# A decoder kernel's routing stage: two row buffers, counts from tile sums, batched transposes and wide rank products

**Trace summary.** How to read it: one execution, slowest core, us unless ns; L and a number is a source line. 1 busy time by engine, 2 the same in 40 slices (tenths; PEclk the granted TensorE clock), 3 DMA queues, 4 the chain that set the end, 5 groups by cost and what they waited for, 6 DMA issues and landing times. The chain is left out here.

```text
span 5369.5 us, 52573 instructions
## 1 busy us (share of the span) xinstructions
PE 4346.1 (81%) x14017; PEld 2218.7 (41%) x14032; DVE 2890.1 (54%) x4215; ACT 1877.5 (35%) x3170; POOL 1548.1 (29%) x1188
## 2 busy tenths in 40 slices
PE   7997434567778677769998998999994689999996
PEld 3443212222223222324654554554553455555553
DVE  7873388569497694856535535545534542222222
ACT  3432256344342442424534534534521012222221
POOL 0100000069194691940000000000000266666663
PEclk9998767789899898989999999999995699999998
DMA  2113401210200102012000000000003048888866
GB/s 95 55 47 127 151 8 39 88 63 0 87 0 24 63 0 87 0 55 85 1 34 22 1 32 24 1 32 16 1 1 142 0 122 194 201 202 195 201 134 158
DMA packets 169146, 374.26 MB, mean 70 GB/s; under 512 B 12560, under 2 KB 48016, under 8 KB 161680
## 3 DMA queue, kind: packets, MB, share of 16 engines
q1 hardware_dynamic: 125968, 271.54, 14.8%
q0 software_dynamic: 43008, 100.69, 9.7%
HBM read 274.66 MB, written 97.52 MB: 69 GB/s over the span
## 5 line engine op out<-in xcount | busy, mean ns | idle before, releaser
L1330 PE MATMUL ps<-mb_ring,ident 128*128 128x512 f32 x1024 | 542.5, 678 | 320.6 <-POOL mb_ring L1219 280.5
L1979 POOL TENSOR_SCALAR rt_at_row<-rt_count,rt_slot_row 128x128 f32<-128x128 f32 x128 | 82.9, 666 | 1917.2 <-DVE rt_entry L2218 1916.7
L1210 POOL TENSOR_TENSOR mb_ring<-mb_u,mb_bcs 128x2048 f32<-128x2048 f32 x128 | 578.1, 4519 | 30.8 <-PE ps L1330 30.1
L2473 PE MATMUL ps<-sp_w_gu,sp_xgT 128*128 x1536 | 529.8, 488 | 1.6 <-ACT sp_xgT L2424 0.8
L1330 PEld LDWEIGHTS ps<-mb_ring,ident 128*128 128x128 f32 x1024 | 208.9, 214 | 651.9 <-POOL mb_ring L1219 303.9
L1270 ACT ACTIVATE ps<-mb_dt,mb_neg_a 128x511 f32<-128x511 f32 x512 | 329.5, 681 | 325.3 <-DVE ps L1367 233.8
L1580 ACT ACTIVATE ca_prob<-ps,ca_ntop,ca_q_scale 128x640 f32<-128x640 f32 (+3 forms) x256 | 267.6, 1045 | 417.5 <-DVE ca_ntop L1790 335.9
L1703 PE MATMUL ps<-ca_pT,ca_v 128*128 128x512 f32 (+3 forms) x1024 | 410.9, 526 | 0.6 <-ACT ca_pT L1591 0.5
L1367 DVE TENSOR_TENSOR_SCAN ps<-ps,mb_ring 128x1024 f32<-128x1024 f32 x160 | 367.4, 2296 | 58.6 <-ACT ps L1270 53.1
L2491 PE MATMUL ps<-sp_w_d,sp_hidT 96*128 x768 | 361.2, 593 | 0.0
L2402 POOL DMA_INDIRECT out_rows<-sp_y,sp_out_idx x192 | 308.2, 1605 | 177.7 <-POOL sp_out_idx L2396 160.2
(11 more groups left out here) (394 smaller groups left out, 7400.9 us busy)
## 6 DMA issues: line engine op xcount, KB each, us to landing
sp_w_gu<-in_guT SPq DMA_DIRECT2D x64, 768.0 KB, 6.8
mb_bcs<-bc_rows SPq DMA_DIRECT2D x32, 1024.0 KB, 11.6
sp_w_d<-in_downT SPq DMA_DIRECT2D x64, 384.0 KB, 8.7
ctx_kv<-tm_kv SPq DMA_DIRECT2D x32, 256.0 KB, 2.1
mb_ring<-residual SPq DMA_DIRECT2D x8, 1024.0 KB, 5.8
sp_parts<-out_rows SPq DMA_DIRECT2D x8, 1024.0 KB, 7.4
tm_x_rows<-in_x SPq DMA_DIRECT2D x4, 1024.0 KB, 5.4
tm_ctxT<-in_ctxT SPq DMA_DIRECT2D x4, 1024.0 KB, 5.8
```

The costliest lines, as they stand in the source:

```text
L1210: pool.tensor_tensor(ring[:, s:s + 2, :, :].rearrange("p s n t -> p (s n) t"), u[:, d % 2, :].rearrange("p (a t) -> p a t", a=1).to_broadc ...
L1330: last = pe.matmul(ps[:, d % 2, :], ident, slot(k)[:, i, :], start=(j == 0 and i == 0), stop=(j == PU - 1 and i == 1))
L2473: last = pe.matmul(ps[:, 2 + s % 2, 0:2 * FI], xgT[:, s % 2, c, :], w_gu[:, w * HC + c, :], start=(c == 0), stop=(c == HC - 1))
```

**Timings so far.**

| | us |
|---|---|
| median of three runs | 5374.09 (5373.04 to 5377.51) |
| the profiled execution | 5371.34 |
| its span | 5369.5 |
| PE busy in the span | 4346.1 |
| DVE busy | 2890.1 |
| ACT busy | 1877.5 |
| POOL busy | 1548.1 |

**Computes.**

```python
logits = x @ gate_weight.T                       # x: layer-normed rows, 2048 x 512
probs = softmax(logits)
top_val, top_idx = lax.top_k(probs, 8)
top_val = top_val / clip(top_val.sum(-1, keepdims=True), 1e-12)
sim = sim.at[diag, diag].set(1.0)
primary_mask = zeros(64, bool).at[top_idx[:, :4].reshape(-1)].set(True)
secondary_mask = zeros(64, bool).at[top_idx[:, 4:].reshape(-1)].set(True)
cand = where(primary_mask[None, :], sim, -inf)
replace = secondary_mask & ~primary_mask & (max(cand, -1) >= 0.5)
mapping = where(replace, argmax(cand, -1), arange(64))
rerouted = mapping[top_idx]; rerouted[:, :4] = top_idx[:, :4]
order = argsort(rerouted.reshape(-1)); tok = order // 8
gu = ragged_dot(x[tok], gate_up_proj.T, group_sizes)
y = ragged_dot(silu(gate) * up, down_proj.T, group_sizes)
out = zeros_like(x).at[tok].add(y * w[:, None])
```

**Patch.**

`route` gets a second buffer `xn1` for the normalised rows, used in turns, each with a semaphore for its store; the loops over batches on TensorE, VectorE and SyncE are unrolled. The gate's load is issued ahead of the load of x's other rows and has its own semaphore, and TensorE waits for the remaining constants only ahead of the ranks. The sums `chosen` are reduced four tiles at a time; two more reductions add them over all 16 tiles (`summed`), and the counts are products of those sums. The transposes of `chosen` and `place` go four to a PSUM bank with one copy a bank, those of `chosen` ahead of the wait for `to`, and the 16 products follow together. The ranks are four products of 512 columns.

```diff
+        xn = [ln.xn, st.sb("xn1", [P, TT, H])]
...
-        turned_sb = st.sb("turned_sb", [NE, 2, P])
+        turned_sb = st.sb("turned_sb", [NE, NT, P])
+        summed = st.sb("summed", [P, 2, NE])
...
             sp.dma_start(x[:, 0:TT, :], tiles_of_x[:, 0:TT]).then_inc(x_in_s, 16)
+            sp.dma_start(gateT[:, :, :], dram["gateT"].rearrange("(c p) e -> p c e", p=P)).then_inc(gate_in, 16)
             sp.dma_start(x[:, TT:, :], tiles_of_x[:, TT:]).then_inc(x_rest_in, 16)
-            sp.dma_start(gateT[:, :, :], dram["gateT"].rearrange("(c p) e -> p c e", p=P)).then_inc(const_in, 16)
...
-            with sp.Fori(0, B) as b:
+            for b in range(B):
                 sp.wait_ge(ln.xn_ready, 1 + b + 1)
-                sp.dma_start(rows_of(xn_rows[0:B * T], b), ln.xn[:, :, :]).then_inc(xn_out, 16)
+                sp.dma_start(rows_of(xn_rows[0:B * T], b), xn[b % 2][:, :, :]).then_inc(xn_out[b % 2], 16)
...
+            def take_turned(k):
+                g = k % (NT // 4)
+                act.wait_ge(later_turned, 1 + k + 1)
+                act.activation(turned_sb[:, 4 * g:4 * g + 4, :],
+                               ps[0:NE, k % 2, :].rearrange("p (a s) -> p a s", a=4), ACT.Copy).then_inc(later_moved, 1)
+
+            for k in range(NT // 4):
+                take_turned(k)
             act.wait_ge(to_turned, 2)
             act.activation(toT[:, :], ps[0:NE, 0, 0:NE], ACT.Copy).then_inc(to_moved, 1)
-            for k in range(2 * NT):
-                act.wait_ge(later_turned, 1 + k + 1)
-                if k >= 2:
-                    act.wait_ge(sent, 1 + k - 1)
-                act.activation(turned_sb[:, k % 2, :], ps[0:NE, k % 2, 0:P], ACT.Copy).then_inc(later_moved, 1)
+            for k in range(NT // 4):
+                take_turned(NT // 4 + k)
...
-            pe.wait_ge(const_in, 1 + 16 * 7)
             every_logit = ps[:, 2:4, :].rearrange("p a n -> p (a n)")
-            with pe.Fori(0, B) as b:
-                ln.tensor(pe, b)
+            for b in range(B):
+                pe.wait_ge(ln.xn_ready, 1 + b + 1)
+                for c in range(HC):
+                    pe.wait_ge(ln.xT_ready, 1 + HC * b + max(c - 1, 0))
+                    for i in range(TT):
+                        last = pe.transpose(ps[:, c % 2, i * P:(i + 1) * P], xn[b % 2][:, i, c * P:(c + 1) * P], ident)
+                    last.then_inc(ln.turned, 1)
                 pe.wait_ge(ln.xT_ready, 1 + HC * b + HC)
+                pe.wait_ge(gate_in, 17)
                 for i in range(TT):
                     for c in range(HC):
-                        last = pe.matmul(every_logit[:, bass.ds(TT * NE * b + i * NE, NE)],
+                        last = pe.matmul(every_logit[:, (TT * b + i) * NE:(TT * b + i + 1) * NE],
                                          xT[:, c, i * P:(i + 1) * P], gateT[:, c, :],
                                          start=(c == 0), stop=(c == HC - 1))
                 last.then_inc(logits, 1)
             pe.wait_ge(chosen_ready, 1 + B)
 
+            pe.wait_ge(summed_ready, 2)
+            pe.matmul(ps[:, 4, 0:2 * NE], ones, summed[:, :, :].rearrange("p s e -> p (s e)"), start=True, stop=True)
             for s in range(2):
-                for n in range(NT):
-                    pe.matmul(ps[:, 4, s * NE:(s + 1) * NE], ones, chosen[:, s, n, :],
-                              start=(n == 0), stop=(n == NT - 1))
-            for s in range(2):
-                for n in range(NT):
-                    last = pe.matmul(ps[0:NE, 5, s:s + 1], chosen[:, s, n, :], ones[:, 0:1],
-                                     start=(n == 0), stop=(n == NT - 1))
+                last = pe.matmul(ps[0:NE, 5, s:s + 1], summed[:, s, :], ones[:, 0:1], start=True, stop=True)
             last.then_inc(counts, 1)
+
+            def turn(k, rows):
+                g = k % (NT // 4)
+                pe.wait_ge(later_moved, 1 + max(k - 1, 0))
+                for a in range(4):
+                    last = pe.transpose(ps[0:NE, k % 2, a * P:(a + 1) * P], rows[:, 4 * g + a, :], ident)
+                last.then_inc(later_turned, 1)
+
+            def send(k, right):
+                g = k % (NT // 4)
+                pe.wait_ge(later_moved, 1 + k + 1)
+                for n in range(4 * g, 4 * g + 4):
+                    last = pe.matmul(ps[:, 6 + n // 8, n % 8 * NE:(n % 8 + 1) * NE], turned_sb[:, n, :], right,
+                                     start=True, stop=True)
+                if g == NT // 4 - 1:
+                    last.then_inc(sent, 1)
+
+            for k in range(NT // 4):
+                turn(k, chosen[:, 1, :, :])
             pe.wait_ge(to_ready, 2)
+            pe.wait_ge(later_moved, 1 + NT // 4)
             pe.transpose(ps[0:NE, 0, 0:NE], to[:, :], ident[0:NE, 0:NE]).then_inc(to_turned, 1)
-            pe.wait_ge(to_moved, 2)
-
-            def times(k, rows, right):
-
-                n = k % NT
-                if k >= 2:
-                    pe.wait_ge(later_moved, 1 + k - 1)
-                pe.transpose(ps[0:NE, k % 2, 0:P], rows, ident).then_inc(later_turned, 1)
-                pe.wait_ge(later_moved, 1 + k + 1)
-                pe.matmul(ps[:, 6 + n // 8, n % 8 * NE:(n % 8 + 1) * NE], turned_sb[:, k % 2, :], right,
-                          start=True, stop=True).then_inc(sent, 1)
-
-            for n in range(NT):
-                times(n, chosen[:, 1, n, :], to[:, :])
-
+            for k in range(NT // 4):
+                send(k, to[:, :])
+
+            pe.wait_ge(const_in, 1 + 16 * 6)
             pe.wait_ge(member_ready, 2)
-            for n in range(NT):
-                out = ps[:, 2 + n // 8, n % 8 * NE:(n % 8 + 1) * NE]
-                pe.matmul(out, before[:, :], member[:, n, :], start=True, stop=False)
-                pe.matmul(out, ones, earlier[:, n, :], start=False, stop=True)
+            for a in range(2):
+                some = slice(8 * a, 8 * a + 8)
+                pe.matmul(ps[:, 2 + a, :], before[:, :], member[:, some, :].rearrange("p n e -> p (n e)"),
+                          start=True, stop=False)
+                pe.matmul(ps[:, 2 + a, :], ones, earlier[:, some, :].rearrange("p n e -> p (n e)"),
+                          start=False, stop=True)
             pe.matmul(ps[0:NE, 5, 4:5], earlier[:, NT, :], ones[:, 0:1], start=True, stop=True).then_inc(ranked, 1)
             pe.wait_ge(tiles_ready, 2)
             pe.matmul(ps[:, 4, 0:NE], tiles[:, 0:1].to_broadcast([NE, P]), before[0:NE, 0:NE], start=True, stop=True)
@@ -2054,8 +2077,13 @@
             pe.wait_ge(past_ready, 2)
             pe.matmul(ps[:, 5, 0:SLOT_TILES], ones[0:NE, :], past[:, :], start=True, stop=True).then_inc(past_summed, 1)
             pe.wait_ge(place_ready, 2)
-            for n in range(NT):
-                times(NT + n, place[:, 0, n, :], toT[:, :])
+            pe.wait_ge(to_moved, 2)
+            turn(4, place[:, 0, :, :])
+            turn(5, place[:, 0, :, :])
+            for k in range(4, 8):
+                send(k, toT[:, :])
+                if k + 2 < 8:
+                    turn(k + 2, place[:, 0, :, :])
...
             def layer_norm(b):
                 own.turn(b)
-                dve.wait_ge(xn_out, 1 + 16 * b)
-                ln.vector(dve, own, b, x[:, :, :].rearrange("p (b i) h -> p b i h", b=B)[:, b])
+                rows = x[:, TT * b:TT * b + TT, :]
+                ln.statistics(dve, own, rows).then_inc(ln.var_ready, 1)
+                dve.wait_ge(ln.sd_ready, 1 + b + 1)
+                dve.wait_ge(ln.turned, 1 + HC * max(b - 1, 0))
+                dve.wait_ge(xn_out[b % 2], 1 + 16 * (b // 2))
+                ln.normalise(dve, own, rows, xn[b % 2]).then_inc(ln.xn_ready, 1)
                 own.end()
 
             dve.wait_ge(x_in_s, 17)
             layer_norm(0)
             dve.wait_ge(x_rest_in, 17)
-            with dve.Fori(1, B) as b:
+            for b in range(1, B):
...
-                    for n in range(TT * b, TT * b + TT):
-                        last = dve.tensor_reduce(chosen[:, s, n, :],
-                                                 hot[:, n, s * SEL:(s + 1) * SEL, :].rearrange("p r e -> p e r"),
-                                                 AX.X, ALU.add)
+                    last = dve.tensor_reduce(chosen[:, s, TT * b:TT * b + TT, :],
+                                             hot[:, TT * b:TT * b + TT, s * SEL:(s + 1) * SEL, :]
+                                             .rearrange("p n r e -> p n e r"), AX.X, ALU.add)
                 last.then_inc(chosen_ready, 1)
-
+            dve.wait_ge(chosen_ready, 1 + B)
+            for s in range(2):
+                last = dve.tensor_reduce(summed[:, s, :], chosen[:, s, :, :].rearrange("p n e -> p e n"), AX.X, ALU.add)
+            last.then_inc(summed_ready, 1)
```

(13 more changed lines are left out.)

**Effect.** Change in run time: -1.1%.

Four executions of the changed kernel took 5303.98, 5317.84, 5314.43 and 5313.32 us, a median of 5313.88 us; four of the kernel before took 5371.81 to 5377.51 us, a median of 5373.57. The ratio is 0.9885, with a 95% interval of 0.9873 to 0.9897: 1.15% faster; the medians are 59.7 us apart.

The account below looks back on a forecast made before the run. No engine was taken as the bound: the routing stage is a chain of hand-overs that all ends up in the kernel's end. The terms sum to 59 us: 5374 - 59 = 5315 us, range 5303 to 5328.

Parts of the forecast that it names:

- Counts from tile sums: Routing stage, counts: the 20.12 us wait becomes two reductions (about 3.4 us) and some 1.4 us of products; gain about 16 us.
- Both products with four transposes a bank: Routing stage: first product's 23.00 us wait leaves about 7 us of products, gain 16; second product, gain 11 us.
- Wide rank products: Routing stage, ranks: 32 products of 0.43 us become four of 512 columns, 1.7 us each at half clock; gain 7 us.
- Four-tile reductions: Routing stage, sums `chosen`: reductions four tiles wide save launch costs alone, the strided read keeping its price; 2 us.
- Slower token products: Token products behind the routing stage: granted clock 0.90 instead of 0.97 costs 67 us, ending near 5382 us; chance of slower 0.02.
- the normalisation: Start of the routing stage, 4037 to 4094 us: two buffers cut a turn from 9.9 to about 8.7 us; gain about 7 us.
- gateT, 4.13 us to issue before: Normalisation loads: gateT, 4.13 us to issue, now stands ahead of the other rows of x.
- both waits of this part: Normalisation: the second statistics' 9.08 us wait for a store and the first transposes' wait behind a constant go with two buffers.

**Why the prediction was right, and where a step of it missed.**

The forecast was 5315 us, and 5313.88 was measured. The main cause is what it rested on: the routing stage is a serial chain ahead of the token products, so each wait that leaves it shortens the kernel. In the traces the stage went from 314.2 to 247.1 us, and VectorE's four waits for TensorE went from 78.2 to 23.4 us in sum, less 3.6 us for the new reductions.

- Counts from tile sums, forecast at 16 us: 15.9 in the traces. With the narrow products put back alone, 15.8 us came back in that stretch. The forecast's own terms, 20.12 us less 3.4 for the reductions and 1.4 for the products, give 15.3. But the wait leaves out 0.96 us in which VectorE still worked beside the counting products, so 21.08 us were there to be replaced, and the terms give 16.3.
- Both products with four transposes a bank, forecast at 16 and 11 us: 15.4 and 12.1. With the round trips put back alone, 15.4 and 11.6 us came back, and the kernel took 5333.84 us. The 7 us of products that the forecast left in the first one are its price at the half clock, 7.03 us; in two of five traces with this code it ran at the full clock in 4.12 and 4.14 us, and the gain was 18.3 us.
- Wide rank products, forecast at 7 us: 8.4. The forecast took all four at the half clock; the granted clock was 0.50 over the first two and 0.96 over the last two. With narrow ones put back alone, 8.5 us came back.
- Four-tile reductions, forecast at 2 us: 1.3. A reduction of 1024 elements with a strided read took 1.8 us, one of 256 took 0.5 us, so the elements are what costs.
- Slower token products, the way to a slower kernel that was named: they did not come. The window of the products shows clock 0.97 before and after, with 957 us busy in both.

The step that missed is the normalisation, forecast at 7 us with a turn of 8.7 us, a turn being the time from one batch's transposes to the next one's. In the traced execution it gave 14.85 us with a turn of 6.95. The forecast added up transposes, copies, table load, square root and normalising, with the granted clock at 0.50 for the whole stage, and left the gate's products out. The clock was not at 0.50 throughout: the trace of the kernel before has 0.71 over the four turns and 0.98 in the last loop. At the full clock a turn is 6.95 us. At the half clock it is 11.28, because the gate's products then take 7.09 us and pace it. Near 8.7 us is only a turn whose transposes ran at the half clock and whose gate products at the full one; the first turn of the kernel with the normalisation part alone took 8.72.

So the term has no one size. The same code took 42.2, 42.5 and 42.6 us in three traces, with a granted clock of 0.93 to 0.95 over the turns, and 49.8 and 50.9 us in two others, with 0.68 and 0.66; against the 57.4 us of before the saving is 15 us in the first kind and 6.5 to 7.6 in the second.

That the median came within 1.1 us of the forecast is therefore in part luck. The ledger of the traced execution sums to 67 us, 8 more than was forecast, and the median lies 10 us above that execution. Two things are known to vary enough for this: the normalisation, and the time ahead of the stage. In eight traces, whose code ahead of the stage is the same, the stage started between 4036.2 us (the changed kernel) and 4042.2 us. No trace was taken of the slower executions of the changed kernel itself, so how their 10 us divide is not shown.

The Trainium skill, in "TensorE: Matmul & The Clock Gate", section "Part 1: The HAM clock gate (the "warmup" mystery)", says that how long a kernel's products run at the half clock differs from run to run. The traces agree: over the turns of one and the same code the granted clock was 0.95 in one and 0.66 in another. Section "HAM oscillation — how this bites in real kernels" of the same page of the Trainium skill says that waits for data between bursts of products bring the clock down again. A kernel with seven extra products on TensorE while it waits for the first rows agrees in part: its clock was up at the first transposes, behind 2.29 us of idle time, and down again 1.3 us later, but whether that idle time or the short waits inside the turns did it is not shown. The kernel gained nothing (5313.94 us).

A smaller point missed too. The forecast held gateT, 4.13 us to issue before, for a delay ahead of x's other rows. gateT took 0.50 us in its new place, and the long issue went to the transfer behind both loads of x. So it belonged to the place in the row of transfers, not to gateT. The forecast also said that two buffers take away both waits of this part. With the new order of loads but one row buffer the first transposes started 11.70 us into the stage instead of 16.54 us, so the order takes the first wait away; and yet the part took 57.2 us, as before, because every batch waited for the store of the one buffer. The two buffers take the second wait away.

**What to carry to other kernels.**

In a serial stage, cost the waits at which the next engine takes up a result, and not the records: 16 round trips of transpose, copy and product were a wait of 23 us; the same products in one row, with the transposes in batches under VectorE's work, leave 7.6. When a wait is taken away, ask what paces the turn next. If it is TensorE in short bursts, cost the turn at both levels of the clock and give the term as two numbers: here they were 7 to 8 us apart, about half of what that part of the change gained. An earlier start gained next to nothing as long as one buffer held every turn back; a second buffer with the old start was not tried.

**What was not expected of the hardware.**

- TensorE was busy for 20.8 of 21.0 us with narrow fp32 products (64 columns and 1 column) for the counts, and the granted clock stayed at 0.50 throughout; 32 narrow rank products stayed at 0.43 us each. With the wide rank products it was 0.50 over 3.6 us and 0.96 over the next 2.0 us.
- The same gate products took 7.09 us in one turn and 3.79 us in the next of one trace, and a kernel whose TensorE was kept busy for 9 us ahead of the turns had both in one trace as well. The 32 records of the first product took 7.03 us in three traces and 4.12 and 4.14 us in two others.
- SyncE spent 4.1 to 4.8 us on the transfer right behind both loads of x, whichever it was, gateT before and `similarity` in the seven other traces.
